# Masking the first two attention rows in the block before, and a new order of GpSimd's work in a tile

**Profile.** One profiled execution on the slowest core, in us unless ns is written; L12 is line 12 of the kernel. 1 busy time (PEld: TensorE's weight loads), 2 busy tenths in 40 slices (PEclk: granted clock), 3 DMA queues, 4 the chain that ended last, 5 costly groups with the idle time before them and its releaser, 6 DMA issues. The chain is left out here.

```text
span 2827.5 us, 56772 instructions
## 1 busy us (share of the span) xinstructions
PE 2530.8 (90%) x23757; PEld 2480.2 (88%) x23757; DVE 1574.9 (56%) x2030; ACT 1315.4 (47%) x1471; POOL 734.8 (26%) x748
## 2 busy tenths in 40 slices
PE   4889899995449999999999997499999997999997
PEld 4789889995449999999999996499999987999997
DVE  5884322333779999999999983833333342000001
ACT  4763120001268888888888872355555541000000
POOL 2552000000276766676667620000000000000000
PEclk8999999997879999999999998799999998999999
DMA  9695456753223434343343313043444325877774
GB/s 375 229 336 216 160 201 261 265 210 133 119 102 141 166 135 155 146 158 143 148 153 151 151 63 104 32 186 143 148 148 148 144 100 204 297 292 287 292 293 172
DMA packets 54058, 516.52 MB, mean 183 GB/s; under 512 B 6048, under 2 KB 15808, under 8 KB 23744
## 3 DMA queue, kind: packets, MB, share of 16 engines
q1 hardware_dynamic: 53616, 514.91, 48.4%
q10 hardware_dynamic: 336, 0.15, 0.0%
HBM read 506.50 MB, written 8.54 MB: 182 GB/s over the span
## 5 line engine op out<-in xcount | busy, mean ns | idle before, releaser
L1132 PE MATMUL banks<-hW,wgt 128*128 128x128 f32 x6144 | 769.7, 279 | 0.0
L1132 PEld LDWEIGHTS banks<-hW,wgt 128*128 128x128 f32 x6144 | 717.2, 192 | 0.0
L1223 POOL TENSOR_SCALAR row<-row 128x1024 f32<-128x1024 f32 x128 | 462.7, 3631 | 116.6 <-POOLq L919 106.6
L1067 DVE SCALAR_TENSOR_TENSOR wgt<-banks,at 128x1024 f32<-128x1024 f32 x384 | 451.5, 1212 | 27.7 <-ACT banks L1196 27.5
L1049 DVE CUSTOM_DVE_ANT_0 score<-row,ebc 128x4096 f32<-128x4096 f32 x96 | 424.9, 4428 | 6.7 <-ACT score L1172 6.7
L1196 ACT ACTIVATE banks<-banks 128x1024 f32<-128x1024 f32 x384 | 382.1, 1007 | 99.4 <-PE banks L1122 95.7
L1172 ACT ACTIVATE score<-score,stats 128x4096 f32<-128x4096 f32 x96 | 355.5, 3704 | 26.9 <-DVE stats L1049 26.9
L1620 DVE TENSOR_TENSOR wgt<-expd,blk 128x1024 f32<-128x1024 f32 x128 | 156.7, 1225 | 296.1 <-ACT expd L1601 296.1
L1122 PE MATMUL banks<-mrow,prow 128*128 128x128 bf16 x3072 | 235.9, 220 | 28.0 <-DVE wgt L1067 27.5
L1568 PE MATMUL banks<-x_ones,wgt 128*128 128x129 f32 x2048 | 257.9, 278 | 3.3 <-DVE wgt L1620 3.3
L1557 PE MATMUL banks<-xhT 128*128 (+1 forms) x2048 | 249.2, 275 | 0.9 <-PEq L1483 0.9
(11 more groups left out here) (263 smaller groups left out, 2546.3 us busy)
## 6 DMA issues: line engine op xcount, KB each, us to landing
blk<-in_adjT_blk_dram SPq DMA_DIRECT2D x64, 2048.0 KB, 7.5
row<-in_adj_dram SPq DMA_DIRECT2D x32, 2048.0 KB, 9.2
at<-in_adjT_blk_dram SPq DMA_DIRECT2D x32, 2048.0 KB, 7.6
blk<-in_adj_cols_dram SPq DMA_DIRECT2D x32, 2048.0 KB, 7.5
ebc<-in_adjT_blk_dram SPq DMA_DIRECT2D x27, 2048.0 KB, 7.5
at_block<-in_adjT_blk_dram SPq DMA_DIRECT2D x18, 2048.0 KB, 7.7
ring_last<-in_adjT_blk_dram SPq DMA_DIRECT2D x8, 2048.0 KB, 7.5
row<-in_adjT_blk_dram SPq DMA_DIRECT2D x7, 2048.0 KB, 8.8
```

The source lines that it names most:

```text
L1067: nc.vector.scalar_tensor_tensor(out=wgt[q % WGT][:, :], in0=ps[:, 2 * (q % BANKS):2 * (q % BANKS) + 2, :] .rearrange("p a c -> p (a c)"), ...
L1132: last = nc.tensor.matmul(ps[:, 6 + u, h * D:(h + 1) * D], wgt[q % WGT][:, k * P:(k + 1) * P], hW[:, (j * HEADS + h) * D:(j * HEADS + h + ...
L1223: nc.gpsimd.tensor_scalar(piece, piece, 0.0, None, ALU.is_equal).then_inc(s_mask, 1)
```

**Old kernel.**

| what | value |
| --- | --- |
| measured time, median of 3 | 2831.66 us |
| the profiled execution's own time | 2829.36 us |
| its span in the trace | 2827.5 us |
| TensorE matmul busy | 2530.8 us (90%) |
| VectorE busy | 1574.9 us (56%) |
| ScalarE busy | 1315.4 us (47%) |
| GpSimd busy | 734.8 us (26%) |
| mean granted TensorE clock | 0.953 |
| TensorE's wait for mcol at the attention's start | 55.3 us, once |

**Reference program.**

```python
x = _layernorm(x + _L0_gnn_ref(...))
x = _layernorm(x + _L1_gnn_ref(...))     # the change is here
x = _layernorm(x + _L2_gnn_ref(...))
x = _layernorm(x + _L3_gnn_ref(...))

def _L1_gnn_ref(h, node_adj, edge_adj, ...):          # both are adj
    ...
    node_support = node_adj_norm @ h                  # diagonal taken out
    edge_output = _gru_cell(node_support, h, edge_Wih, edge_Whh, edge_bih, edge_bhh)
    edge_support = _gat_head(h, node_adj_norm, edge_adj_norm, gat_W[0], gat_a[0])
    for i in range(1, HEADS):                         # 3 heads, averaged
        edge_support = edge_support + _gat_head(...)
    node_output = _gru_cell(edge_support / HEADS, h, node_Wih, ...)
    return de[:, None] * edge_output + dn[:, None] * node_output

def _gat_head(h, node_adj, edge_adj, W, a):
    hW = h @ W
    ...
    att = jnp.where(edge_adj > 0, e_plus[None, :], NEG_INF)
    att = jnp.where(edge_adj < 0, e_minus[None, :], att)
    att = jax.nn.softmax(att, axis=1)
    return att * edge_adj @ hW
```

**Patch.** The two row tiles 0 and 1 are now both loaded in the edge GRU's block, and GpSimd masks both there in eight pieces. The attention's block no longer loads row tile 1 and begins on GpSimd with the maxima of tile 0. Within an attention tile, GpSimd's sum over the heads of the tile before moves from ahead of the four masks to behind the second, and the input of the inverse (thrice) from behind the second mask to behind the third.

```diff
+                    s_mask = sem("gat_row_masks")
+                    MASKS = 4
+                    MCH = N // MASKS
...
-                            sp.dma_start(row[:, 0:N], adj[0:P, :]).then_inc(s_row[0], 16)
+                            for u in range(2):
+                                sp.dma_start(row[:, u * N:(u + 1) * N], adj[u * P:(u + 1) * P, :]).then_inc(s_row[u], 16)
...
+                        @block.gpsimd
+                        def _(pool):
+                            for u in range(2):
+                                pool.wait_ge(s_row[u], 16)
+                                for m in range(MASKS):
+                                    nc.gpsimd.tensor_scalar(row[:, u * N + m * MCH:u * N + (m + 1) * MCH],
+                                                            row[:, u * N + m * MCH:u * N + (m + 1) * MCH], 0.0, None,
+                                                            ALU.is_equal).then_inc(s_mask, 1)
...
-                            load_row(1, 1)
                             sp.dma_start(blk[0][:, :], adjT[0]).then_inc(s_blk[0], 16)
...
-                            for t in range(2):
-                                for m in range(MASKS):
-                                    row_mask(t, t, m)
                             pool.wait_ge(s_init, 1)
                             shift_rows(0, 0)
                             thrice(0, 0)
...
                                 if left:
                                     shift_rows(t + 1, 1 - u)
-                                if not (isinstance(t, int) and t == 0):
-                                    add_heads(t - 1)
                                 for m in range(MASKS):
+                                    if m == 2 and t >= 1:
+                                        add_heads(t - 1)
                                     if left >= 3:
                                         pool.wait_ge(s_nm, (t + 2) * HEADS + (m + 1) // 2)
                                         row_mask(t + 3, 1 - u, m)
-                                    if left and m == 1:
+                                    if left and m == 2:
                                         thrice(t + 1, 1 - u)
```

More of the change, by code:

```diff
@@ L960, in build @@
             SLOTS, BANKS, WGT = 2, 3, 4
-            MASKS = 4
-            MCH = N // MASKS
             with ExitStack() as cl:
@@ L975, in build @@
                 nrem = stats[:, 6 * HEADS:7 * HEADS]
-                s_mask, s_nm, s_den = [sem(f"gat_{k}") for k in ("row_masks", "negmax", "den")]
+                s_nm, s_den = [sem(f"gat_{k}") for k in ("negmax", "den")]
                 s_blk = [sem(f"gat_blk_in{i}") for i in range(2)]
```

**Forecast.** It took a serial GpSimd-VectorE chain to bound the attention's start, VectorE the edge GRU and TensorE the steady tiles. Sum: 2831.7 - 13.5 + 2.5, about 2820.5 us; range 2813 to 2828.

**After the run.** The kernel now needs 0.66% less time.

The changed kernel takes 2813.1 us (median; 2811.34 to 2814.36), against 2831.68 us of the kernel before: 18.6 us less, ratio 0.9934 with a 95% interval of 0.9917 to 0.9952.

What follows compares the result with a forecast made beforehand.

Steps and rivals of the forecast that it cites:

- the allowance: Attention's start: 1 us taken off the 14.5 us gain in case the score passes stay stretched (about 5.24 against 4.43 us).
- the whole sum: Whole kernel: 2831.7 - 13.5 + 2.5, about 2820.5 us.
- the hand-over: Attention's start: masks leave the serial GpSimd-VectorE chain, so mcol is complete near 786.3 instead of 800.9, 14.5 us earlier.
- The step that failed: Steady attention tiles: TensorE sets the pace, so GpSimd's new order of masks, sums and inverse's input counts as zero.
- The cost in the GRU: Edge GRU: about 30 us of masks overlap VectorE's work; 5 us lost if stretched throughout, 2.5 us taken.
- The row cited for VectorE's pace: Edge GRU: profile window read as VectorE setting the pace, 8.77 of 10 us busy.
- The rival that was feared: Attention tiles: early masks collide with VectorE, 0.6 us in each of 32, full 5 us in GRU; about 2842 us; slower 0.04.

**Why the prediction was right in its direction and wrong in its size.**

The forecast was 2820.5 us (its terms add up to 2820.7), 11.2 us gained, with a range of 2813 to 2828 us; measured were 2813.1 us, 18.6 us gained, at the very edge of the range. The change is two independent gains, and only one of them had been forecast.

- **Main cause, forecast: the row masks left the chain at the attention's start.** With the move alone the kernel took 2820.83 us, 11.1 us less than the kernel before beside it (2831.96 us). In the trace the stretch from the edge GRU's last operation to the first weighing fell from 57.8 to 42.2 us. VectorE's first operation there, which sets the diagonal of a masked row, no longer waits 10.76 us for four masks, and GpSimd, no longer busy with row 1, takes the maxima up at 778.97 us, within 0.3 us of the last score's end (2.6 us late before). The forecast was 14.5 us less 1 us in case the score passes stayed stretched; it measured 15.6 us. All three passes ran at 4.42 us, so the allowance was not needed. That the move alone came out where the whole sum had put it is luck in part: the hand-over gave 2.1 us more than its term, and the GRU in that run cost 2.6 us more than its own.
- **Second cause, not forecast: the new order within a tile.** The step that failed is "In the steady tiles TensorE sets the pace; the new order ... which I count as zero". VectorE set the pace there, and the order was worth 7.0 us: with the order alone the kernel took 2824.93 us, against 2831.96 us. A GpSimd operation that falls due during a score pass of VectorE is held and finishes only after the pass. Before, masks fell into a pass in every other tile, and in one such tile the two pairs took 9.53 and 8.55 us in place of 5.5 us; VectorE then waited for the last mask, 22.9 us in 14 waits. In the new order a small sum takes the hold (3.73 us in place of 0.46 us) and the masks run free (mean 2.81 us, before 3.63 us). VectorE's waits for masks are gone; waits of 0.55 us in 28 tiles for the inverse's input (GpSimd's three-column operation ahead of VectorE's reciprocal), 15.4 us, came in their place. The net, 7.5 us less waiting, is about the 7.0 us won. The prediction took the inverse's input to come earlier after the wait for the sums; it came too late for VectorE, since it now stands behind the held sum and a third mask.
- **Why TensorE seemed the pacesetter.** It was busy 20.00 of 20 us in each window from 820 to 880 us, the first tiles, and its recorded waits for the weighing were only 16.0 us over 28 times. But TensorE's ends are modelled, and over the steady tiles, 1000 to 1600 us, its lead is small: 588.15 us busy against 583.58 us of VectorE. With the inverse's input made one step earlier, VectorE's 15.4 us of waits were gone, the tiles were 17.0 us shorter and the kernel took 2796.74 us. VectorE, which had little idle time in a tile beside such waits, set the pace. With them gone both engines are full (600.00 and 598.28 of 600 us), and no run here shows which of the two paces that kernel. What should have been read is each wait of VectorE for GpSimd in the tiles.
- **The cost in the GRU** was put at 2.5 us with a bound of 5 us. In the changed kernel it measured 3.8 us; with the move alone, and with the inverse's input made earlier, it measured 5.1 us, just above what was bounded. The row cited for VectorE's pace has TensorE busier (9.02 of 10 us against 8.77), yet the 3.8 us lost are VectorE's own stretch, so the reading held. VectorE's operations were not stretched throughout: five operations lost 0.72 or 0.78 us each, 3.8 us in all, and a mask began during each of them or up to 0.3 us before it.
- **The rival that was feared**, masks colliding with VectorE in every tile after the reorder, went the other way: before the change they collided, and the new order took them out of the passes.

The steady tiles as the windows show them (columns: stretch, length, busy us of TensorE, its weight loads, VectorE, ScalarE, GpSimd, granted clock, DMA share, GB/s), first before the change and then with the inverse's input made earlier:

```profile
1000.00:1600.00 600.00, 588.15 (x6154) 580.54 (x6153) 583.58 (x443) 504.92 (x465) 408.45 (x316) 1.00 0.39 149
...
1000.00:1600.00 600.00, 600.00 (x6328) 596.99 (x6326) 598.28 (x459) 519.00 (x480) 381.50 (x329) 1.00 0.40 154
```

The GRU's loss as VectorE's timeline of the changed kernel shows it, the second operation held and the third not:

```profile
712.64 0.68 DVE L598 TENSOR_TENSOR edge_diff<-x,edge_cand 128x512 f32<-128x512 f32 x1
713.35 1.41 DVE L599 SCALAR_TENSOR_TENSOR edge_diff<-edge_rz,edge_diff 128x512 f32<-128x512 f32 x1
714.80 0.69 DVE L601 SCALAR_TENSOR_TENSOR edge_diff<-edge_diff,edge_cand 128x512 f32<-128x512 f32 x1
```

and the mask beside them:

```profile
713.07 2.87 POOL L950 TENSOR_SCALAR row<-row 128x1024 f32<-128x1024 f32 x1
```

The Trainium skill, "SBUF — State Buffer", section "Who interferes with whom", says that a VectorE operation with two inputs in SBUF contends with a GpSimd operation that reads SBUF, and calls the contention an exclusive lock; of VectorE's two-port modes it says that the one that comes second fully blocks until the first is done. For GpSimd the traces agree: a small sum over the heads that began in a score pass ended at 1302.90 us, 0.3 us after the pass. For VectorE they do not: the operation at 713.35 us met a mask that ran until 715.94 us and was done at 714.76 us, and the one after it ran at its full 0.69 us with the mask still going. Had it blocked until the mask was done, it would have lost about 2.6 us; it lost 0.72 us. The measurement decides.

The GRU lost 5.1 us in two profiles and 3.8 us in a third with the same masks because the masks fell against other operations. They began 12.1 us after the GRU's first bias addition in the changed kernel, and 10.7 and 10.9 us after it in the two others. There seven of VectorE's operations lost 0.18 to 0.78 us, 4.25 us in all, and one waited 0.77 us for TensorE. Which of the two patterns the executions without a profile had is open; no experiment was made on that.

**What to carry to other kernels.**

When two engines are both nearly full, find the pacesetter by the waits of the one whose durations are measured, not by the busy share of the one whose ends are modelled: 15.4 us of VectorE's waits were worth 16.4 us of the kernel's time, where TensorE's record showed 8.5 us. Read the busy shares over many tiles, too: the first three windows of 20 us had TensorE at 100%, while 600 us of steady tiles had it at 98% and VectorE at 97%. Where long passes of VectorE hold GpSimd's operations, put a small operation that nobody waits for soon at the place where GpSimd meets the pass, and the large ones in the gaps; then look at what stands behind the held one and is needed next. Work moved off a serial start into a busy stage has a price there, here 3.8 to 5.1 us for 23.1 to 23.6 us of masks, well below the 15.6 us that the start gave back.

**What the runs showed of the hardware that was not expected.**

- A three-column operation of GpSimd, 0.26 us alone, took 3.42 us when it began during a score pass, and a sum of 0.46 us took 3.73 us: here the hold went by what was left of the pass, not by the size of what was held.
- The hold is unequal. A score pass holds GpSimd to the pass's end; a mask of 2.8 us cost an operation of VectorE's GRU at its start at most 0.78 us (0.18 to 0.78 us over three profiles), and one that followed while the mask still ran took its full 0.69 us and no more.
- The time won by making the inverse's input earlier exceeded the waits removed a little (17.0 us in the tiles for 15.4 us of waits). A likely reason, not shown by itself: a wait also broke VectorE's overlap of one operation's end with the next one's start: between the weighings around the reciprocal there was a gap of 0.80 us in the changed kernel (1277.70 to 1278.50 us) and none with the earlier input (the weighing at 1298.39 us follows straight on). In 28 tiles such gaps would make 22.4 us, more than was won, so other things took some of it back.
